# KAN second layer: the high rows times both parts of the weights in one 512-column product

**Profile.** How to read it: one execution, slowest core, us unless ns; L and a number is a source line. 1 busy time by engine, 2 the same in 40 slices (tenths; PEclk the granted TensorE clock), 3 DMA queues, 4 the chain that set the end, 5 groups by cost and what they waited for, 6 DMA issues and landing times. The chain is left out here.

```text
span 2186.9 us, 36859 instructions
## 1 busy us (share of the span) xinstructions
PE 2000.8 (91%) x11576; PEld 1547.7 (71%) x11576; DVE 1453.2 (66%) x3006; ACT 1124.2 (51%) x1610; POOL 619.1 (28%) x614
## 2 busy tenths in 40 slices
PE   4898898799999968899999889999999999999997
PEld 2454454445445537788888778889888989888887
DVE  8767667666666646776576546667766767766774
ACT  4667676466667633322222334556545656545553
POOL 3465465322303014276877100000100000110001
PEclk9999999799999988999999999999999999999998
DMA  3354345100000029345375699999989999998963
GB/s 124 116 173 141 134 149 192 58 10 20 30 0 0 0 57 284 90 128 181 124 232 162 236 384 383 362 372 375 355 347 369 376 372 374 367 357 350 375 245 107
DMA packets 160125, 465.48 MB, mean 213 GB/s; under 512 B 23780, under 2 KB 94179, under 8 KB 130737
## 3 DMA queue, kind: packets, MB, share of 16 engines
q1 hardware_dynamic: 153040, 457.42, 55.8%
q0 software_dynamic: 7008, 7.18, 1.8%
HBM read 379.12 MB, written 87.56 MB: 213 GB/s over the span
## 5 line engine op out<-in xcount | busy, mean ns | idle before, releaser
L1999 PE MATMUL psum<-k_w,k_basis_h 128*128 128x256 f32 (+1 forms) x3040 | 637.8, 308 | 16.5 <-DVE k_basis_l L2076 16.1
L1999 PEld LDWEIGHTS psum<-k_w,k_basis_h 128*128 128x128 f32 x3040 | 494.5, 192 | 50.0 <-DVE k_basis_l L2076 20.2
L1999 PE MATMUL psum<-k_w,k_basis_l 128*128 128x256 f32 (+1 forms) x1520 | 464.4, 306 | 0.0
L1968 ACT ACTIVATE k_square<-k_a,marks 128x1024 f32<-128x1024 f32 x152 | 173.7, 1143 | 387.8 <-DVE k_a L2095 299.1
L1946 POOL DMA_INDIRECT out<-k_Y,k_token x38 | 67.7, 1781 | 902.7 <-DVE k_Y L2143 815.7
L1999 PEld LDWEIGHTS psum<-k_w,k_basis_l 128*128 128x128 f32 x1520 | 292.0, 192 | 12.1
L2076 DVE SCALAR_TENSOR_TENSOR k_basis_l<-k_square,k_basis_h 128x1024 fp32r<-128x1024 f32 x228 | 279.6, 1226 | 7.8
L850 DVE CUSTOM_DVE_ANT_0 psum<-psum,x_mask_bias 128x512 f32<-128x512 f32 x256 | 176.8, 700 | 112.3 <-PE psum L598 92.2
L1971 ACT ACTIVATE k_square<-k_square 128x1024 f32<-128x1024 f32 x228 | 241.8, 1061 | 7.2
L1703 ACT ACTIVATE m_hidden<-psum,m_b 128x512 f32<-128x512 f32 x128 | 88.2, 689 | 280.7 <-PE psum L1645 273.0
L853 DVE TENSOR_REDUCE s_neg_max<-psum 128x1 f32<-128x512 f32 x256 | 168.5, 684 | 79.8 <-PE psum L598 79.3
(11 more groups left out here) (331 smaller groups left out, 3807.2 us busy)
## 6 DMA issues: line engine op xcount, KB each, us to landing
k_w<-w_split SPq DMA_DIRECT2D x152, 1024.0 KB, 8.3
first_w<-w_split SPq DMA_DIRECT2D x38, 2048.0 KB, 7.9
k_w<-w_split SPq DMA_DIRECT2D x38, 2048.0 KB, 10.6
c_raw<-in_kan_sl_W SPq DMA_DIRECT2D x128, 256.0 KB, 4.2
w_split<-c_high SPq DMA_DIRECT2D x128, 256.0 KB, 2.7
w_split<-c_low SPq DMA_DIRECT2D x128, 256.0 KB, 3.1
listed<-d_blank SPq DMA_DIRECT2D x1, 8712.0 KB, 32.0
first_taken<-listed SPq DMA_DIRECT2D x19, 264.0 KB, 2.7
```

The costliest lines, as they stand in the source:

```text
L1968: ins = act.activation(s, a1[:], ACT.Tanh, bias=const["grid"][:, u:u + 1])
L1999: ins = pe.matmul(o, x[:, r, q, at], w[:, part, q, :], start=(first and q == 0 and i == 0 and opens), stop=(last and q == 3 and i == 2), s ...
```

**Starting point.**

- time, median of 3: 2188.38 us (2185.1 to 2188.98)
- profiled execution: its time, its span: 2188.7 us, 2186.9 us
- busy over the span: TensorE, weight loads, VectorE, ScalarE: 91%, 71%, 66%, 51%
- matrix products of L1999 in the chain that ended last: 25% of the span
- 1800 to 2000 us: TensorE, VectorE, ScalarE busy: 198.74, 140.28, 112.90 us
- the same stretch: granted clock, DMA share: 1.00, 0.93
- one turn, 1615.31 to 1662.50 us (chain through TensorE and the h0 steps): 47.19 us
- one turn, 1756.84 to 1804.21 us (chain through `Y` and its DMAs): 47.37 us

**Task.**

```python
h0 = layernorm(x) * g0 + b0                       # (T, 256)
basis0 = (1 - tanh((h0[..., None] - grid) * .5) ** 2).reshape(T, 256 * 8)
z = basis0 @ kan_sl_W0 + b0                       # (T, 512)
h1 = layernorm(z) * g1 + b1
basis1 = (1 - tanh((h1[..., None] - grid) * .5) ** 2).reshape(T, 512 * 8)
kan_out = basis1 @ kan_sl_W1 + b1                 # (T, 256)
out[t] += w_full[t, e] * kan_out[t]
```

**Modification.** The second layer's weights lie as (q, part, column) instead of (part, q, column), in DRAM and in SBUF, so that the high and low parts of a block are 512 adjacent columns. For each block and row tile, the high rows multiply both parts in one product of 512 columns, into a PSUM bank of the row tile's own (banks 2 and 3); the low rows then multiply the high part, added to the first 256 columns. `output` adds the two halves of the bank: one operation writes the second half times the share, a second adds the first half times the share. The weight loads' sizes, the first layer's products and the order of the units are as before.

```diff
-    Z_BANK, Y_BANK, H_BANK, T_BANK = 0, 2, 3, 4
+    Z_BANK, Y_BANK, H_BANK, T_BANK = 0, 2, 4, 5
...
-                def products(outs, m, r, w, first, last):
+                def first_products(u, m, r):
...
+                def second_products(u, m, r):
+
+                    pe.wait_ge(basis_ready, m + 1)
+                    for q in range(4):
+                        both = w1[:, u, q].rearrange("p x n -> p (x n)")
+                        for t in range(GT):
+                            at = slice(t * P, (t + 1) * P)
+                            pe.matmul(psum[:, Y_BANK + t, :], basis_h[:, r, q, at], both,
+                                      start=(u == 0 and q == 0), stop=(u == U1 - 1 and q == 3), skip_group_check=True)
+                            ins = pe.matmul(psum[:, Y_BANK + t, 0:D], basis_l[:, r, q, at], w1[:, u, q, 0, :],
+                                            start=False, stop=(u == U1 - 1 and q == 3), skip_group_check=True)
                     ins.then_inc(unit_used, 1)
...
                 def output(turn):
                     dve.wait_ge(unit_used, unit1(turn, U1 - 1) + 1)
                     dve.wait_ge(meta_step, 2 * turn + 2)
+                    if not (isinstance(turn, int) and turn == 0):
+                        dve.wait_ge(added, turn * GT * 16)
                     for t in range(GT):
-                        dve.tensor_scalar(Y[:, t, :], psum[:, Y_BANK, t * D:(t + 1) * D], share[:, t:t + 1], None,
-                                          ALU.mult).then_inc(y_ready, 1)
+                        dve.tensor_scalar(Y[:, t, :], psum[:, Y_BANK + t, D:2 * D], share[:, t:t + 1], None,
+                                          ALU.mult).then_inc(y_half, 1)
+                    for t in range(GT):
+                        dve.wait_ge(y_half, turn * GT + t + 1)
+                        dve.scalar_tensor_tensor(Y[:, t, :], psum[:, Y_BANK + t, 0:D], share[:, t:t + 1], Y[:, t, :],
+                                                 ALU.mult, ALU.add).then_inc(y_ready, 1)
```

More of the change, by code:

```diff
@@ L1036, in __init__ @@
         self.w0 = nc.dram_tensor("w0_split", (E, U0, P, 2 * 4 * F2), F32).ap()
-        self.w1 = nc.dram_tensor("w1_split", (E, U1, P, 2 * 4 * D), F32).ap()
+        self.w1 = nc.dram_tensor("w1_split", (E, U1, P, 4 * 2 * D), F32).ap()
 def experts(nc, X, psum, const, dram, store):
@@ L1468, in ends_of @@
         src = src.rearrange("o p g n -> (o p) g n")
-        dst = self.store.w1.rearrange("e g p (x q n) -> x q e p g n", x=2, q=4)[:, c, one, :, at, :]
+        dst = self.store.w1.rearrange("e g p (q x n) -> x q e p g n", x=2, q=4)[:, c, one, :, at, :]
         return src, [dst[x].rearrange("o p g n -> (o p) g n") for x in range(2)]
@@ L1862, in sem @@
             return ctx.enter_context(nc.semaphore(f"k_{name}"))
-        w0_rest, w1 = sb("w0", [P, U0 - first.AHEAD, 2, 4, F2], F32R), sb("w1", [P, U1, 2, 4, D], F32R)
+        w0_rest, w1 = sb("w0", [P, U0 - first.AHEAD, 2, 4, F2], F32R), sb("w1", [P, U1, 4, 2, D], F32R)
         w0 = [first.weights[u][:] if u < first.AHEAD else w0_rest[:, u - first.AHEAD] for u in range(U0)]
@@ L1885, in kan_experts @@
             sem("a1_ready"))
-        y_ready, added = sem("y_ready"), sem("added")
+        y_half, y_ready, added = sem("y_half"), sem("y_ready"), sem("added")
         with nc.Block() as block:
@@ L1910, in fetch1 @@
                         sp.wait_ge(unit_used, unit1(turn - 1, u) + 1)
-                    sp.dma_start(w1[:, u].rearrange("p x q n -> p (x q n)").bitcast(F32),
+                    sp.dma_start(w1[:, u].rearrange("p q x n -> p (q x n)").bitcast(F32),
                                  store.w1[bass.ds(e, 1), u].rearrange("o p m -> (o p) m")).then_inc(w1_in[u], 16)
@@ L1992, in _ @@
             def _(pe):
-                def products(outs, m, r, w, first, last):
+                def first_products(u, m, r):
                     pe.wait_ge(basis_ready, m + 1)
                     for q in range(4):
-                        for t, (o, opens) in enumerate(outs):
+                        for t in range(GT):
                             at = slice(t * P, (t + 1) * P)
                             for i, (x, part) in enumerate(((basis_h, 0), (basis_h, 1), (basis_l, 0))):
-                                ins = pe.matmul(o, x[:, r, q, at], w[:, part, q, :],
-                                                start=(first and q == 0 and i == 0 and opens),
-                                                stop=(last and q == 3 and i == 2), skip_group_check=True)
+                                ins = pe.matmul(psum[:, Z_BANK + t, :], x[:, r, q, at], w0[u][:, part, q, :],
+                                                start=(u == 0 and q == 0 and i == 0),
+                                                stop=(u == U0 - 1 and q == 3 and i == 2), skip_group_check=True)
+                    ins.then_inc(unit_used, 1)
+                def second_products(u, m, r):
[8 more added lines that the diff above has]
+                                            start=False, stop=(u == U1 - 1 and q == 3), skip_group_check=True)
                     ins.then_inc(unit_used, 1)
@@ L2029, in first_layer @@
                         pe.wait_ge(w0_in[u], 16 * turn + 16)
-                        products([(psum[:, Z_BANK + t, :], True) for t in range(GT)], unit0(turn, u), room0(turn, u),
-                                 w0[u], u == 0, u == U0 - 1)
+                        first_products(u, unit0(turn, u), room0(turn, u))
                         if u == 1 and not (isinstance(turn, int) and turn == 0):
@@ L2039, in second_layer @@
                         pe.wait_ge(w1_in[u], 16 * turn + 16)
-                        products([(psum[:, Y_BANK, t * D:(t + 1) * D], t == 0) for t in range(GT)],
-                                 unit1(turn, u), room1(turn, u), w1[:, u], u == 0, u == U1 - 1)
+                        second_products(u, unit1(turn, u), room1(turn, u))
                         if u == 3 and ahead:
```

**Estimate beforehand.** The loop from TensorE through `Y`, the two indirect DMAs and `pass_on` was to become the limit in every turn: about 0.55 us over 17 turns, 9 us, plus some 0.5 us at the end, giving 2197 us, between 2186 and 2206.

**After the run.** New time over old: 0.9967, so close to no change.

The changed kernel takes 2179.35 us (median of 20 runs, 2170.84 to 2186.09), the kernel before 2185.8 us in the same 20 rounds (2182.6 to 2188.98): a ratio of 0.9967 with a 95% interval of 0.9959 to 0.9974, so 0.33% or some 6.5 us faster.

What follows compares the result with a forecast made beforehand.

Steps and rivals of the forecast that it cites:

- The gain on TensorE: Second layer on TensorE: a block and row tile from 0.36 to about 0.353 us, 0.45 us a turn, 8 us in all.
- The longer output: `output` on VectorE: three operations before the first `Y`, about 1.35 us; DMAs, `pass_on` and everything behind some 0.9 us later.
- The step that failed: VectorE's 5.71 us idle wait for both DMAs doesn't absorb the delay; the second loop grows by about 0.7 us.
- The two loops: KAN stage: TensorE's own work 47.19 us a turn; loop through `Y`, DMAs and `pass_on` 47.37 where it shows, slack 0.1 to 0.2.
- the 0.2 us that the prediction allowed that loop for four units: Second loop: its first four second-layer units, 11.77 us, give back 0.2 us; units before `Y` give back nothing.
- The other side: DMAs land sooner as TensorE's waits thin weight traffic; 0.45 us a turn counts, 2181 us; faster by over 0.2%: chance 0.13.
- The end: End of the kernel, last `output`: some 0.5 us added, on top of the 9 us over 17 turns.

**Why the prediction was wrong.**

The prediction was a slower kernel: 2197 us, between 2186 and 2206, from 2188.38. The kernel took 2179.35 us beside 2185.8, so it became faster.

**The gain on TensorE: right in size.** The prediction said that a 512-column product and a 256-column one take about 0.353 us where three of 256 columns take 0.36, worth 0.45 us a turn or 8 us in all if TensorE set the pace. The trace after shows 0.353 us a pair, in some turns 0.347, and the second layer's units take 2.80 to 2.81 us in place of 2.88. The two terms of the sum were each a little off: from the wide product to the next start it is 0.238 us on average, where 0.233 was assumed, and from the narrow one 0.117, where 0.120 was. One unit in eight gains nothing, since TensorE waits behind it for a basis that VectorE can make only after the h0 step; it takes 3.36 us in both traces. Over a turn the eight units save 0.53 us in the profiled execution of the change, and 0.43 us in that of the same products with a shorter `output`. Over the 19 turns that is 8 to 10 us, at the upper end of what was measured (5.7 to 9.0 us by the interval, 6.5 by the medians). This is the main cause of the measured gain: with the 512-column product alone taken back, and the layout, the banks and the longer `output` left as they are, the kernel took 2187.16 us, 1.0002 times the kernel before (0.9993 to 1.0012).

**The longer output: the length right, its effect wrong.** The prediction said that the first `Y` would be ready 0.9 us later; it is 0.78 us (1.26 in place of 0.48 after the start).

**The step that failed** is the one that said that VectorE's idle time "doesn't absorb this, since it is spent waiting for those DMAs", so that the loop through `Y`, the DMAs into the result and `pass_on` would grow by 0.7 us a turn and set the pace in every turn. It took the two DMAs' lengths as fixed. They are not: part of each is waiting behind weights in the same DMA engines. A 1 MB fetch of weights goes out as `output` starts, ahead of the first DMA, and a 2 MB fetch, issued when TensorE ends a turn's first unit, 5.6 us after the start of `output`, is ahead of the second. In 13 turns of the kernel before and of the change, the first DMA landed 0.54 to 0.71 us after the 1 MB fetch and the second 0.49 to 0.74 us after the 2 MB fetch, whether the first was issued 1.43 or 2.22 us after the start of `output`. So the first DMA, issued later, took less (4.62 us in place of 5.21), the second was issued 7.71 us after the start of `output` in place of 7.51, and what follows is tied to TensorE's progress and not to `Y`: from the issue of the 2 MB fetch to the end of the wait in `pass_on` it was 8.60 us before and 8.41 after.

The longer `output` put into the kernel before by itself left the wait's end at 14.09 us after the start of `output` (14.23 before) and cost 0.10% (0.00 to 0.21%), where 0.4 to 0.5% was due if the delay went through; the short `output` put back into the changed kernel, which leaves the products with the low weights out of `Y`, took 2179.37 us, 0.9958 times the kernel before (0.9942 to 0.9974), which is not clear of the change's 0.9967. With the 2 MB fetch cut to 1 MB in the kernel before, which leaves the low parts of these weights out, the wait's end moved from 14.23 to 12.07 us. No run took away the 1 MB fetch; that the first DMA waits for it is read from the landings, and from the end of the kernel, where no fetch is left and this DMA takes 3.7 us.

**The two loops, misjudged too.** The prediction took TensorE's own loop as 47.19 us a turn and gave the loop through the DMAs a slack of 0.1 to 0.2. With the 2 MB fetch halved and the products as before, the 13 turns took 46.94 to 46.95 us each, so that is the loop through TensorE and the h0 steps; the kernel before took 47.26 and already waited some 0.31 us a turn for the other, which had no slack. The gain on TensorE counts all the same, and not just the 0.2 us that the prediction allowed that loop for four units: a turn became 0.70 us shorter in the profiled pair. The landing that this loop waits for hangs on a fetch that goes out with TensorE's own progress, and all eight units lie between one such fetch and the next.

**The other side** that the prediction named, 2181 us, had nearly the measured time, 2179.35, by a neighbouring mechanism: TensorE's gain counts and the loop through the DMAs keeps its length. But its reason, that TensorE's waits thin out the traffic of the weights, is not what happened. The load of the DMA engines stayed where it was (a share of 0.93 from 1800 to 2000 us before, 0.94 after); the room for the longer `output` was there before, as that `output` put alone into the kernel before left the wait's end where it was. That 2181 us came so close is in part luck.

**The end:** some 0.5 us were forecast for the last `output`, with no turn after it; from its start to the end of the kernel the traces show 11.25 us before and 12.31 after, and 12.12 with the longer `output` alone, so it cost 0.9 to 1.1 us. From the start of the last second layer to the end, its own gain included, it is 36.0 us before and 36.35 after.

**What stays open.** In the profiled pair, TensorE's wait ahead of the second layer's first unit fell from 0.21 to 0.05 us a turn, and the turn with the last first layer was 1.7 us shorter. Neither is shown to come from the change: the wait was 0.14 and 0.15 us in two executions with the old product width, and 0.15 in one with the new products and the short `output`; and that last turn was also 1.4 us shorter in one of the first two. They make up most of the difference between the profiled pair's 11.9 us and the medians' 6.5. Nor was it found why a pair takes 0.353 us, when three products of 256 columns take 0.360.

**What to carry to other kernels.**

A wait for a DMA is no fixed length. Before a delay at its issue is added to the path, look at what else stands in the DMA engines when it is issued: where it lands with the end of another transfer, an issue that comes later within that transfer costs nothing (here 0.78 us later), and issuing it sooner gains nothing. The quick reading is to measure the landing from the issue and the landing of the neighbouring transfer as well as from its own issue; the distance that stays the same over the turns and in both traces names what sets it.

**What the runs showed of the hardware.**

An indirect DMA of 128 KB, issued from GpSimd beside a stream of weights on SyncE's queue, does not share the engines evenly with it. The 2 MB fetch moves in 128 pieces of 16 KB, from 1631.08 to 1637.46 us in the turn shown of the kernel before; the second indirect DMA, issued at 1633.00, has its first piece move at 1636.25 and its last by 1638.2. The first one did the same behind its 1 MB fetch: issued at 1625.80, it moved from 1628.78 to 1631.8, while that fetch ended at 1631.12. The second one's time from issue to the end of the wait behind it was 6.7 us on average beside 2 MB, and 4.2 beside 1 MB.

The Trainium skill, in "DMA: Bandwidth & Descriptors", section "Queues, rings and completion order", states that each DMA engine takes turns between the queues that have work for it, and drains a whole packet, typically 9 to 17 descriptors, before it switches. By that rule a transfer of 128 pieces over 16 engines, eight for each engine (an estimate from the count in the trace), could go through in one packet, and a small DMA that comes after it would wait for nearly all of it. The trace agrees as to the order, with the first pieces of the small DMA in the last 1.2 us of the 6.4 in which the fetch moved; how the pieces were grouped into packets no run here shows.
